# A later statistics' sum on TensorE, and narrow tiles that take only their own pieces

## The diff under test

It has two parts. The sum for the second statistics stands in the first triple of a group, and moves from ahead of the convolution of tile 0 to ahead of the convolution of tile 2. The last sum of the kernel, which has no group behind it, stays.

The last tile of a band can be narrower than 128 columns: tiles 4, 13 and 44 of each channel have 2, 3 and 2 pieces with data. The high and low splits, the transposes, the convolution, GpSimd's mask and the copy of the halo now take only those pieces. In the diagonal tiles 9, 22 and 39 of each channel the masks leave out what lies left of the diagonal: VectorE's mask starts 40, 80 and 120 columns in, GpSimd's 1, 2 and 3 pieces in. On PE, triples whose five tiles (three convolved, two transposed ahead) are not all full are written out instead of looped.

```diff
+    n_pieces = [-(-min(TIN, BW * (b + 1) - STEP * t) // XC) for c, b, t in TILES]
+    left_of_diag = [max(0, BW * b - STEP * t) for c, b, t in TILES]
 
     EDGES = [(n, BW * (b + 1) - STEP * (t + 1)) for n, (c, b, t) in enumerate(TILES)
              if b < NBAND - 1 and t == band_tiles(b) - 1 and BW * (b + 1) > STEP * (t + 1)]
@@ -656,7 +660,8 @@
                 act.wait_ge(transposed, N + 1)
                 wait(act, convolved, N - NB3 + 1)
                 wait(act, halo_out, N - NB3 + 1)
-                nc.scalar.copy(XT[:, n % NB3, 0, :, 2:P + 2], psT[n % NB3][:, :, :]).then_inc(hi_ready, 1)
+                np = n_pieces[n]
+                nc.scalar.copy(XT[:, n % NB3, 0, 0:np, 2:P + 2], psT[n % NB3][:, 0:np, :]).then_inc(hi_ready, 1)
 
             def copy_edge(g, n, w):
 
@@ -798,8 +803,9 @@
             def split_lo(g, n):
                 N = NT * g + n
                 dve.wait_ge(hi_ready, N + 1)
-                nc.vector.tensor_tensor(XT[:, n % NB3, 1, :, 2:P + 2], psT[n % NB3][:, :, :],
-                                        XT[:, n % NB3, 0, :, 2:P + 2], ALU.subtract).then_inc(lo_ready, 1)
+                np = n_pieces[n]
+                nc.vector.tensor_tensor(XT[:, n % NB3, 1, 0:np, 2:P + 2], psT[n % NB3][:, 0:np, :],
+                                        XT[:, n % NB3, 0, 0:np, 2:P + 2], ALU.subtract).then_inc(lo_ready, 1)
 
             def evict(g, n):
                 c, b, t = TILES[n]
@@ -811,7 +817,9 @@
                 if n % NTC == 0:
                     dve.wait_ge(wback_ready, chan(g, c) + 1)
                 if is_diag[n]:
-                    nc.vector.tensor_tensor(y, y, mask_at(b, t, c0, c1), ALU.mult).then_inc(conv_masked, 1)
+                    d0 = max(c0, left_of_diag[n])
+                    y_diag = psY[n % NB3][:, :, d0:c1]
+                    nc.vector.tensor_tensor(y_diag, y_diag, mask_at(b, t, d0, c1), ALU.mult).then_inc(conv_masked, 1)
                     dve.wait_ge(conv_masked, ND * g + DIAG_BEFORE[n] + 1)
                 nc.vector.scalar_tensor_tensor(out=xs, in0=y, scalar=col(wback, c), in1=xs,
                                                op0=ALU.mult, op1=ALU.add, accum_out=sums[:, n:n + 1]
@@ -1078,9 +1086,10 @@
             def mask_tile(g, n):
                 c, b, t = TILES[n]
                 pool.wait_ge(diag_normed, ND * g + DIAG_BEFORE[n] + 1)
-                v = xn[:, n % NB3, :, :, :]
-                m = mask_at(b, t, 0, TIN)
-                m = bass.AP(m.tensor, m.offset, [m.ap[0], [-XC, NPC], [1, K], [-1, XC]])
+                i0, i1 = left_of_diag[n] // XC, n_pieces[n]
+                v = xn[:, n % NB3, i0:i1, :, :]
+                m = mask_at(b, t, XC * i0, TIN)
+                m = bass.AP(m.tensor, m.offset, [m.ap[0], [-XC, i1 - i0], [1, K], [-1, XC]])
                 nc.gpsimd.tensor_tensor(v, v, m, ALU.mult).then_inc(xn_ready, 1)
 
             def halo_from(g, n):
@@ -1101,13 +1110,14 @@
             def halo_to(g, n):
 
                 c, b, t = TILES[n]
+                np = n_pieces[n]
                 N = NT * g + n
                 wait_alone(pool, halo_in, N + 1)
                 wait_alone(pool, lo_ready, N + 1)
                 for e, _ in EDGES:
                     if n > e and (c, t) == (TILES[e][0], TILES[e][2]):
                         wait_alone(pool, edge_copied, 16 * K * (NEDGE * g + edges_before(n)))
-                nc.gpsimd.tensor_copy(halo[:, t, :, :, :], XT[:, n % NB3, :, :, P:P + 2]).then_inc(halo_out, 1)
+                nc.gpsimd.tensor_copy(halo[:, t, :, 0:np, :], XT[:, n % NB3, :, 0:np, P:P + 2]).then_inc(halo_out, 1)
 
             def add_bias(g, u):
                 c = STREAM[u][0]
@@ -1162,19 +1172,19 @@
             pe.wait_ge(table_ready, 8)
             pe.wait_ge(const_ready, 7)
 
-            def transpose(N, m):
+            def transpose(N, m, np=NPC):
 
                 wait(pe, lo_ready, N - NB3 + 1)
                 pe.wait_ge(xn_ready, N + 1)
-                for i in range(NPC):
+                for i in range(np):
                     last = nc.tensor.transpose(psT[m][:, i, :], xn[:, m, i, :, :].rearrange("p k c -> p (k c)"), ident[:, :])
                 last.then_inc(transposed, 1)
 
-            def convolve(N, m, c):
+            def convolve(N, m, c, np=NPC):
                 pe.wait_ge(lo_ready, N + 1)
                 pe.wait_ge(halo_in, N + 1)
                 wait(pe, evicted, N - NB3 + 1)
-                products = [(i, sh, xp, wp) for i in range(NPC) for sh in range(3)
+                products = [(i, sh, xp, wp) for i in range(np) for sh in range(3)
                             for xp, wp in ((0, 0), (0, 1), (1, 0))]
                 for j, (i, sh, xp, wp) in enumerate(products):
                     lo_c = max(0, PADC - XC * i)
@@ -1187,14 +1197,33 @@
                                             start=(j == 0), stop=(j == len(products) - 1), skip_group_check=True)
                 last.then_inc(convolved, 1)
 
-            def triple(N, c, ahead=NB3, results_of=None):
-
+            def triple(N, c, ahead=NB3, results_of=None, first=None):
+
+                pieces = [NPC if first is None else n_pieces[(first + i) % NT] for i in range(NB3 + 2)]
                 for i in range(NB3):
                     if i < ahead:
-                        transpose(N + i + 2, (i + 2) % NB3)
-                    if i == 0 and results_of is not None:
+                        transpose(N + i + 2, (i + 2) % NB3, pieces[i + 2])
+                    if i == NB3 - 1 and results_of is not None:
                         sum_results(results_of)
-                    convolve(N + i, i, c)
+                    convolve(N + i, i, c, pieces[i])
+
+            def looped(j):
+
+                return all(n_pieces[(NB3 * j + i) % NT] == NPC for i in range(NB3 + 2))
+
+            def triples(first, c, lo, hi):
+
+                while lo < hi:
+                    end = lo
+                    while end < hi and looped(end):
+                        end += 1
+                    if end - lo > 1:
+                        with pe.Fori(lo, end) as j:
+                            triple(first + NB3 * j, c)
+                    else:
+                        end = lo + 1
+                        triple(first + NB3 * lo, c, first=NB3 * lo)
+                    lo = end
 
             def sum_means(g):
 
@@ -1213,20 +1242,16 @@
 
                 first = NT * g
                 pe.wait_ge(w_built, chan(g, 0) + 1)
-                triple(first, 0, results_of=g - 1 if before else None)
-                with pe.Fori(1, NTC // NB3) as j:
-                    triple(first + NB3 * j, 0)
+                triple(first, 0, results_of=g - 1 if before else None, first=0)
+                triples(first, 0, 1, NTC // NB3)
                 pe.wait_ge(w_built, chan(g, 1) + 1)
-                triple(first + NTC, 1)
-                with pe.Fori(NTC // NB3 + 1, SUM1[0] if after else 2 * NTC // NB3 - 1) as j:
-                    triple(first + NB3 * j, 1)
+                triples(first, 1, NTC // NB3, SUM1[0] if after else 2 * NTC // NB3 - 1)
                 if after:
-                    triple(first + NB3 * SUM1[0], 1)
+                    triples(first, 1, SUM1[0], SUM1[0] + 1)
                     sum_means(g + 1)
-                    triple(first + NB3 * SUM1[1], 1)
+                    triples(first, 1, SUM1[1], SUM1[1] + 1)
                     sum_variances(g + 1)
-                    with pe.Fori(SUM1[1] + 1, 2 * NTC // NB3 - 1) as j:
-                        triple(first + NB3 * j, 1)
+                    triples(first, 1, SUM1[1] + 1, 2 * NTC // NB3 - 1)
 
             sum_means(0)
             sum_variances(0)
@@ -1234,11 +1259,11 @@
             transpose(1, 1)
             group(0, False, True)
             for g in range(1, G - 1):
-                triple(NT * g - NB3, 1)
+                triple(NT * g - NB3, 1, first=NT - NB3)
                 group(g, True, True)
-            triple(NT * (G - 1) - NB3, 1)
+            triple(NT * (G - 1) - NB3, 1, first=NT - NB3)
             group(G - 1, True, False)
-            triple(NT * G - NB3, 1, 1)
+            triple(NT * G - NB3, 1, 1, first=NT - NB3)
             sum_results(G - 1)
```

## What the kernel has to compute

```python
# layer 0: causal mask, depthwise 6 x 11 convolution, causal mask
causal_mask = jnp.tril(jnp.ones((H, W), dtype=bool))
xm = jnp.where(causal_mask, x, 0)
y = jax.lax.conv_general_dilated(xm, weight[:, None, :, :], window_strides=(1, 1),
        padding=((5, 0), (5, 5)), dimension_numbers=('NCHW', 'OIHW', 'NCHW'), feature_group_count=C)
y = jnp.where(causal_mask, y, 0)

# layer 1: add a bias that depends on i - j, one value per channel, made by a small MLP
bias = table[i - j + (n - 1)]

x = x + layer0(_gn(x))   # _gn: (v - mean) / sqrt(var + eps) over each group of 2 channels
x = x + layer1(_gn(x))
```

## The kernel as it stood

| | |
|---|---|
| time, median of 3 runs | 2635.06 us (2629.83 to 2635.5) |
| profiled execution, its own time | 2638.45 us |
| its span | 2636.7 us |
| VectorE (DVE) busy | 2304.3 us, 87% |
| TensorE (PE) busy, mean granted clock | 1979.8 us, 75%, 0.912 |
| ScalarE (ACT) busy | 1660.3 us, 63% |
| GpSimd (POOL) busy | 1260.7 us, 48% |
| convolution matmuls (L1184), transposes (L1170) | 25920, 2880 |
| DMA | 894.88 MB, mean 339 GB/s |

### Its profile

How to read it: one execution, slowest core, us unless ns; L and a number is a source line. 1 busy time by engine, 2 the same in 40 slices (tenths; PEclk the granted TensorE clock), 3 DMA queues, 4 the chain that set the end, 5 groups by cost and what they waited for, 6 DMA issues and landing times. The chain is left out here.

```text
span 2636.7 us, 76763 instructions
## 1 busy us (share of the span) xinstructions
PE 1979.8 (75%) x28880; PEld 1876.5 (71%) x28880; DVE 2304.3 (87%) x4175; ACT 1660.3 (63%) x3051; POOL 1260.7 (48%) x1988
## 2 busy tenths in 40 slices
PE   4289988888687876878778877888868778899800
PEld 0289887878687776877778776787768778899800
DVE  7799988899888997899888998889988899778846
ACT  2167766766576675766667666666656757687722
POOL 1123235535545454454555445554554546475543
PEclk9999998999899999999898999999889998999955
DMA  9775649999899998999989998999989997797999
GB/s 337 273 243 170 233 136 384 393 371 351 329 408 377 380 337 332 402 359 385 354 334 396 359 366 329 378 392 362 348 329 395 384 373 297 284 355 274 334 370 360
DMA packets 313546, 894.88 MB, mean 339 GB/s; under 512 B 42272, under 2 KB 42272, under 8 KB 311296
## 3 DMA queue, kind: packets, MB, share of 16 engines
q1 hardware_dynamic: 198528, 576.64, 59.3%
q10 hardware_dynamic: 114832, 316.22, 31.0%
HBM read 576.36 MB, written 316.53 MB: 339 GB/s over the span
## 5 line engine op out<-in xcount | busy, mean ns | idle before, releaser
L1184 PEld LDWEIGHTS psY<-wsplit,XT 128*128 128x128 f16 x25920 | 1607.2, 102 | 355.9 <-DVE XT L801 128.6
L1184 PE MATMUL psY<-wsplit,XT 128*128 128x168 f16 (+5 forms) x25920 | 1635.9, 223 | 290.7 <-DVE XT L801 240.2
L659 ACT CAST XT<-psT 128x512 f16<-128x512 f32 x720 | 414.8, 576 | 561.0 <-PE psT L1170 325.5
L1110 POOL COPY halo<-XT 128x16 f16<-128x16 f16 x720 | 318.9, 443 | 657.5 <-DVE XT L801 647.3
L801 DVE TENSOR_TENSOR XT<-psT,XT 128x512 f16<-128x512 f32 x720 | 493.8, 686 | 140.3 <-ACT XT L659 139.4
L1084 POOL TENSOR_TENSOR xn<-xn,mask 128x512 f32<-128x512 f32 x336 | 423.7, 1261 | 387.5 <-ACT xn L647 325.8
L829 DVE BATCH_NORM_STATS2 entries<-ring 128x6 f32<-128x512 f32 x872 | 551.4, 679 | 61.3 <-DMA ring<-in_x 61.0
L1170 PE MATMUL psT<-ident,xn 128*128 128x128 f32 x2880 | 480.3, 292 | 98.2 <-POOL xn L1084 77.6
L1119 POOL TENSOR_TENSOR ring<-ring,bias 128x1024 f32<-128x1024 f32 x181 | 408.4, 2258 | 253.7 <-ACT ring L708 253.6
L647 ACT ACTIVATE xn<-kept_c_band,normp 128x512 f32<-128x512 f32 (+2 forms) x496 | 398.4, 803 | 48.3 <-DMA kept_c_band<-in_x 26.9
L1170 PEld LDWEIGHTS psT<-ident,xn 128*128 128x128 f32 x2880 | 317.8, 146 | 107.4 <-POOL xn L1084 72.5
(11 more groups left out here) (81 smaller groups left out, 486.2 us busy)
## 6 DMA issues: line engine op xcount, KB each, us to landing
ring<-in_x SPq DMA_DIRECT2D x628, 512.0 KB, 8.6
out<-ring ACTq DMA_DIRECT2D x282, 512.0 KB, 6.1
kept_c_band<-in_x SPq DMA_DIRECT2D x224, 512.0 KB, 8.1
out<-kept_c_band ACTq DMA_DIRECT2D x224, 512.0 KB, 7.0
band<-in_x SPq DMA_DIRECT2D x48, 1024.0 KB, 11.3
out<-band ACTq DMA_DIRECT2D x45, 1024.0 KB, 8.7
ring<-out SPq DMA_DIRECT2D x90, 512.0 KB, 9.5
bias<-bias_scratch SPq DMA_DIRECT2D x16, 1793.5 KB, 8.5
```

The costliest lines, as they stand in the source:

```text
L659: nc.scalar.copy(XT[:, n % NB3, 0, :, 2:P + 2], psT[n % NB3][:, :, :]).then_inc(hi_ready, 1)
L1110: nc.gpsimd.tensor_copy(halo[:, t, :, :, :], XT[:, n % NB3, :, :, P:P + 2]).then_inc(halo_out, 1)
L1184: last = nc.tensor.matmul(psY[m][:, 0:rows, o + lo_c:o + hi_c], XT[:, m, xp, i, 2 - sh:2 - sh + P], wsplit[:, c, wp, K * sh:K * sh + rows, ...
```

## Measured

Faster: a run takes 1.8% less time than it did.

The changed kernel takes 2586.66 us (median of 4 runs, 2585.05 to 2591.38), the kernel before 2635.28 us (2629.83 to 2635.82) in the same comparison: a ratio of 0.9821, 95% interval 0.9807 to 0.9835. That is 48.6 us less; 45 us were forecast.

The account below looks back on a forecast made before the run. VectorE (87% busy) and the DMA queues were taken to bound the kernel, and a chain of waits at group boundaries; 35 us from the boundaries plus 10 us from narrow tiles gave 45 us less, 2590 us, range 2568 to 2614.

Parts of the forecast that it names:

- the wait at the group boundary: At 7 group boundaries, VectorE's 5.85 us wait before tile 3's low split shrinks by 5.6 us: 39 us, of which 35 stay.
- The DMA share behind the boundary: Behind each group boundary the DMA share falls to 0.43 for 10 us; this hole should close too.
- TensorE's own idle time: At each group boundary PE idles 7.87 us before the sum, then runs the first tile's convolution at low clock, 3.76 us.
- The term for the narrow tiles: VectorE's low splits lose 14 us and its masks some 17 us; a third of these 31 us, 10 us, counts.
- the share lost to full queues: In mid-group, at DMA share 1.01, a faster VectorE waits for loads, so only 10 of 31 us count.
- GpSimd's shorter work: GpSimd's savings from the narrow tiles and masks are off the path and add nothing to the forecast sum.
- a way to the other side: Unrolled PE code comes late: some 4 us wait at two stretches per group, ending at 2650 us; chance of slower 0.04.

## Looking back

### Why the prediction was right, and where one term was wrong

**The main cause is the wait at the group boundary.** The prediction said that at each of 7 boundaries between groups VectorE loses 5.85 us: TensorE waits for the inputs of the statistics' sum before it transposes tile 3, and VectorE's next work is that tile's low split. It said that 35 of these 39 us would stay gained. With the move of the sum alone the kernel takes 2599.16 us, 37.4 us less than the kernel before and three quarters of the change's 48.6 us. The trace shows it at the place: before, VectorE sat idle for 5.13 to 5.86 us ahead of the low split of tile 3 at each of the seven boundaries, 39.1 us in all, and with the sum moved it does so at none. Its waits of this kind fall by 39.8 us over the whole span (139.4 to 99.6 us). The DMA share behind the boundary rose as well, as was forecast: at the one looked at, from 0.43 to 0.89 with the whole change. It did so at five of the seven; at the first and the last of them a hole of some 10 us with a share of about 0.3 stays.

**TensorE's own idle time wasn't what cost.** With the sum one tile later instead of two, TensorE still stood idle for 4.98 us at a boundary and ran at a mean granted clock of 0.61 in the 7 us behind, which is mostly the lower of its two levels, 1.2 GHz; the kernel took 2593.97 us, no more than with two tiles. So the order on TensorE counts only as far as it feeds VectorE. The Trainium skill, "TensorE: Matmul & The Clock Gate", section "Loop structure matters more than you think", sketches a loop in which a long idle wait ahead of a matmul makes it run at the low clock. The trace of the kernel before agrees (idle 7.87 us, then a clock of 0.56 and a convolution of 3.76 us for 2.12 us elsewhere), yet curing only part of it lost nothing here.

**The term for the narrow tiles was right only in sum.** The prediction took 31 us of shorter work on VectorE, from low splits and masks that take only the columns with data, and let a third of it, 10 us, count, because the DMA queues are full in the middle of a group and a faster VectorE would wait for loads there. The two groups of rows shrank by 26.2 us (11.0 for the low splits, 15.2 for the masks). With the sum moved and the narrow splits and masks on the other engines, but with TensorE's program left looped and its tiles full, the kernel takes 2578.81 us: 20.4 us less than with the moved sum alone. So the share lost to full queues was mis-sized: VectorE's waits for DMA did not grow in that kernel, they are 117.6 us against 123.2 us with the moved sum alone. The prediction also put GpSimd's shorter work, here 41.0 us less busy time, off the path. No run takes it apart from VectorE's, so how the 20.4 us divide between the engines is open.

**The longer program was left out of the sum, and it has a cost.** Narrow tiles on TensorE need more of its loop bodies (a body is three tiles) written out. The prediction named this only as a way to the other side, some 4 us at each of two stretches per group and 2650 us in the end. The change, in which TensorE does less work but has 2.02 MB of code fetched instead of 0.98 MB, takes 2586.66 us, 7.9 us more than the 2578.81 us of the kernel that differs only in TensorE's looped code and full tiles. With full tiles everywhere and the sum moved, 5, 14 and 30 written-out bodies per group took 2599.16, 2605.97 and 2614.05 us. The 10 us that one term was too small and the 7 to 8 us left out nearly cancel, and that is why 45 us were forecast and 48.6 us came: this part of the agreement is luck.

**The parts don't add up alone.** The narrow tiles with the sum left at its old place took 2633.27 us, 3.3 us less than before, while with the sum moved they bring 12.5 us (2599.16 to 2586.66 us). In the profiled execution with the old place VectorE's waits for DMA were 23.1 us longer than before, which took most of the 35.7 us by which its busy time fell. Why the loads give less room with the old boundary wasn't tested; the stop at each boundary, after which the queues are short of work and then full again, is a plausible cause and no more.

**How the code costs time is open.** The traces show that it costs only where the DMA queues are full. At the end of the first group, which has a DMA share of 0.60, the kernel with all bodies written out is as far as the one with loops (373.27 and 373.38 us); at the end of the last group, after a stretch with a share of 0.97, it is 14.9 us behind. That fits two things. TensorE may have its next instructions late because their fetch stands in full queues: its idle time ahead of the transposes, 109.1 us with the loops, is 117.9 us with 14 and 123.4 us with 30 bodies written out. Or the fetches take time from the loads and stores: their share of the 16 engines rose from 0.2% to 0.6% with all bodies written out, and 0.4% of 2612 us is 10 us, of the order of the 14.9 us measured. VectorE's largest wait for loads was 79.3 us there and 66.5 us with the looped code, but it was 79.0 us with 14 bodies too, so it doesn't grow with the code as the time does. No run separates the two. It isn't shown either that the first group would be sensitive to late instructions or loads at all, as it is another mix of work.

### What to carry to other kernels

Where engines work through fixed orders, look behind a wait for what stands after it in the waiting engine's order and feeds the engine that sets the pace: moving one small matmul behind the next tile's transpose gave 42.6 us in 2636, and moving it further gave no more. Price a written-out loop body by the code that has to be fetched for it, above all where the DMA queues are full: here about 5 to 8 us per MB of code fetched, which ate more than a third of what the narrow tiles brought (7.9 of 20.4 us).

### What the runs showed of the hardware

Code that is written out instead of looped isn't free in time on TensorE even though that engine is busy for only three quarters of the span: 2.8 MB more of instructions, 0.3% of the 895 MB that the kernel moves, made it 14.9 us, 0.6%, slower. A looped body is not fetched again for each turn: with loops the queue took 60 packets for the whole kernel, and with the same 240 bodies (30 in each of 8 groups) all written out 231. The Trainium skill, "Runtime: NRT & Kernel Launch", section "Instruction fetch mechanics", has the instructions fetched in blocks of 16 KiB, calls the cost of crossing such a block mostly hidden, and says that kernels prefer full unrolling where possible. The blocks agree with the rows (3.78 MB in 231 packets, 16 KB each), the advice doesn't agree here: with its loops whole the same kernel was 2599.16 us, and with none of them 2614.05 us.
